# Ten filler matmuls and one reordered vector step at the start of an expert layer

**Trace summary.** The page is one execution under the profiler, slowest core; times in us unless marked ns, Lnnn a source line. Parts: engine busy times, 40 slices in busy tenths (PEclk is TensorE's granted clock), DMA queues, the critical chain, the costliest instruction groups (busy, mean ns, idle before and its releaser), DMA issues.

```text
span 503.8 us, 6121 instructions
## 1 busy us (share of the span) xinstructions
PE 434.5 (86%) x1754; PEld 252.8 (50%) x1756; DVE 336.8 (67%) x729; ACT 233.5 (46%) x377; POOL 63.8 (13%) x112
## 2 busy tenths in 40 slices
PE   4678596987969989999989999999997869899996
PEld 2533362544536565454554343444444546668785
DVE  0997989786656774233576589597848845775572
ACT  4988869567968552303124312232032115644431
POOL 5000000000010000000000000010140332374333
PEclk9679678998989999999999999999999988999999
DMA  8989400000000100000000000072010012013142
GB/s 281 295 258 385 187 0 0 1 0 1 0 3 0 55 2 0 1 0 1 1 2 0 0 1 0 31 251 59 25 43 1 17 48 59 29 44 87 58 122 69
DMA packets 25356, 30.44 MB, mean 60 GB/s; under 512 B 3267, under 2 KB 19856, under 8 KB 25320
## 3 DMA queue, kind: packets, MB, share of 16 engines
q1 hardware_dynamic: 22711, 26.56, 16.5%
q0 software_dynamic: 1568, 2.92, 1.7%
q10 hardware_dynamic: 1040, 0.52, 0.4%
HBM read 19.73 MB, written 10.26 MB: 60 GB/s over the span
## 4 chain that ended last, share of the span: by engine, by line
PE 49%; DVE 27%; ACT 10%; issue 10%; POOL 2%; DMA 1%; SPq 0%; DVEq 0%; POOLq 0%; ACTq 0%
PE bank L1365 8%; PE bank L1179 5%; DVE pr_ring L2145 4%; PE bank L1444 4%; PE bank L1428 3%; PE bank L1429 3%; PE bank L1140 3%; PE bank L1313 2%; PE bank L1029 2%; DVE y_units L1571 2%; DVE y_units L1582 2%; PE bank L1435 2%; DVE t_units L1577 2%; PE bank L1354 2%; DVE hr_ring L1949 2%
## 5 line engine op out<-in xcount | busy, mean ns | idle before, releaser
L1365 PE MATMUL bank<-pr_ring,hW 128*128 128x512 f32 (+3 forms) x198 | 93.8, 558 | 9.2 <-DVE pr_ring L2145 8.2
L2145 DVE SCALAR_TENSOR_TENSOR pr_ring<-adjT,regR,bank 128x512 f32<-128x512 f32 (+3 forms) x99 | 63.9, 680 | 27.5 <-PE bank L1354 26.2
L1365 PEld LDWEIGHTS bank<-pr_ring,hW 128*128 128x128 f32 (+1 forms) x198 | 33.4, 190 | 42.6 <-DVE pr_ring L2145 28.5
L1029 PE MATMUL bank<-y_units,msg 128*128 128x512 f32 (+3 forms) x66 | 34.3, 652 | 17.3 <-DVE y_units L1592 17.3
L1949 DVE TENSOR_TENSOR hr_ring<-hr_ring,bank 128x512 f32<-128x512 f32 (+1 forms) x48 | 29.4, 620 | 22.8 <-ACT hr_ring L822 18.7
L1140 PE MATMUL bank<-hr_ring,W2s 128*128 128x512 f32 (+1 forms) x96 | 44.3, 548 | 0.0
L822 ACT ACTIVATE hr_ring<-bank,b1c 128x512 f32<-128x512 f32 (+1 forms) x48 | 29.8, 629 | 15.7 <-PE bank L999 15.7
L997 PE MATMUL bank<-zhi,W1hi 128*128 128x512 f32 (+1 forms) x48 | 34.9, 726 | 0.1
L598 POOL DMA_INDIRECT xg<-rowx,slot x22 | 22.2, 1010 | 64.8 <-DVE slot L1703 58.2
L1029 PEld LDWEIGHTS bank<-y_units,msg 128*128 128x128 f32 (+1 forms) x66 | 13.7, 221 | 30.9 <-DVE y_units L1592 21.9
L604 POOL DMA_INDIRECT yg<-pr_ring,goes x23 | 22.1, 963 | 44.3 <-DVE pr_ring L2174 43.4
(11 more groups left out here) (356 smaller groups left out, 867.8 us busy)
## 6 DMA issues: line engine op xcount, KB each, us to landing
xg<-zeros SPq DMA_DIRECT2D x1, 6110.0 KB
wall<-in_w SPq DMA_DIRECT2D x2, 1364.0 KB
adjT<-in_adjT SPq DMA_DIRECT2D x1, 2560.0 KB
xblk<-xg SPq DMA_DIRECT2D x30, 65.0 KB, 1.8
adjT<-in_adjT SPq DMA_DIRECT2D x1, 1650.0 KB
adjT<-in_adjT SPq DMA_DIRECT2D x3, 512.0 KB, 5.7
adjT<-in_adjT SPq DMA_DIRECT2D x1, 1024.0 KB
W1f<-in_W SPq DMA_DIRECT2D x1, 1024.0 KB, 11.9
```

The source lines that it names most:

```text
L1029: mm = nc.tensor.matmul(B_GNN[:, 0:w], msg[0:r, j, :], y_units[0:r, g % RINGY, i, 0:w], start=(j == 0), stop=(j == T - 1))
L1365: nc.tensor.matmul(B_ACC[:, 0:w], hW[0:r, j, k * P:(k + 1) * P], ring[0:r, 0:w], start=(k == 0 and j == 0), stop=(k == K - 1 and j == T - ...
L2145: nc.vector.scalar_tensor_tensor(out=pr_ring[0:r, 4 + p % R_RING, 0:w], in0=adjT[0:r, j, cols(c)], scalar=g_col[0:r, j, k:k + 1], in1=B_F[ ...
```

**Timings so far.**

| | before |
|---|---|
| median of 3 runs | 506.44 us |
| profiled execution, its own time | 505.56 us |
| span of the profiled execution | 503.8 us |
| TensorE busy | 434.5 us (86%) |
| VectorE busy | 336.8 us (67%) |
| ScalarE busy | 233.5 us (46%) |
| mean granted TensorE clock | 0.954 of full |
| attention ends, last GRU's products | about 404 to 410 us |
| first expert block's first transposition | 412.43 us |

**Task.**

```python
x = x + _L0_gnn_ref(_layernorm(x), adj, ...)
x = x + _L0_ffn_ref(_layernorm(x)[None], ...)[0]
x = x + _L1_gnn_ref(_layernorm(x), adj, adj, ...)   # attention (3 heads), then a GRU cell
x = x + _L1_ffn_ref(_layernorm(x)[None], ...)[0]

def _gru_cell(x, hstate, Wih, Whh, bih, bhh):
    gi = x @ Wih.T + bih
    gh = hstate @ Whh.T + bhh
    ir, iz, inn = jnp.split(gi, 3, axis=1)
    hr, hz, hn = jnp.split(gh, 3, axis=1)
    r = jax.nn.sigmoid(ir + hr)
    z = jax.nn.sigmoid(iz + hz)
    n = jnp.tanh(inn + r * hn)          # the "middle step": r * hn + inn
    return (1.0 - z) * n + z * hstate   # the "blend"

def _L1_ffn_ref(x, router_w, w1, w2, w3):   # 8 experts, top 2, hidden 341
    ...
    h = jax.nn.silu(h1) * h3
    y = jnp.einsum('neh,ech->nec', h, w2)
    out = jnp.einsum('ne,nec->nc', gates, y)
```

**Change tried.** Behind the last GRU's products, and ahead of the wait for the block list, TensorE issues `keep(10)`. On VectorE the middle step of the last GRU moves from between the first two blocks' copies to a place ahead of both.

```diff
@@ experts() on TensorE
                 pe.wait_ge(s["tables_in"], 48 + 80)
                 last_gates()
+                keep(10)
                 pe.wait_ge(s["list_set"], 1)
@@ experts() on VectorE
                 link(nc.vector.memset(hbuf[:, :, 3 * HP - 1:3 * HP], 0.0))
+                gat_side(("mid", 1, C - 1))
                 block_turned(0)
-                gat_side(("mid", 1, C - 1))
                 block_turned(1)
```

**After the run.** Run time stayed within half a per cent, down by 0.48%.

The changed kernel takes 503.58 us (median of 20 runs, 502.12 to 505.9), the one before, run beside it, 506.07 us. The ratio is 0.9952, with a 95% interval of 0.9932 to 0.9972: faster by 0.48%, about 2.4 us (1.4 to 3.4 us). One of the 20 runs before took 634.57 us, and the ratio is that of the fast runs alone. The profiled execution has a span of 501.1 us, against 503.8 us before.

A forecast was written before the change was run, and what follows sets the result against it. The prediction took VectorE to set the pace behind the first block's multiplication and TensorE to bound the later blocks. 506.4 us minus 1.2 for the held clock, with 0 for the reordered step, gave 505.2 us, range 503.3 to 506.7.

The forecast's parts named there:

- The ten fillers end inside the wait and delay nothing: At the seam: ten products take 2.2 us within TensorE's 2.72 us wait, end near 411.9 and leave about 0.5 us idle.
- The clock will stay at full: Behind the seam's wait: with the fillers the granted TensorE clock stays at full, instead of 0.55 from 413 us.
- The way to the other side: Ten products don't suffice: the clock falls a little later, over denser work, costing up to 1 us, 507.4 us.
- The first block's two pairs of up products shrink by 0.6 us each, so its multiplication comes 1.2 us earlier: First block: each pair of up products shrinks by 0.6 us, bringing its silu and multiplication 1.2 us earlier.
- Then VectorE sets the pace, and what the second and third blocks save on TensorE turns into waiting for VectorE: Behind the first block's multiplication: VectorE's copy and five 0.50 us operations don't shorten, so only 1.2 us pass on.
- The reordered step is worth nothing: Last GRU's middle step on VectorE: ends earlier, but its result was already there before the blend's turn; worth 0.
- the gain behind the fillers: From the first block on: full clock brings 1.2 us, passed on to the GRU's result, last tile's routing and later blocks.
- faster by over 0.5%: Whole kernel: the outcome of a time lower by over 0.5%, given a chance of 0.17.

**Why the prediction came out as it did.**

**What caused the outcome.** Behind the attention and its GRU cell TensorE used to wait 2.72 us for the first expert block's rows, and the granted clock then fell to 1.2 GHz from 413.1 to about 419.9 us. Ten filler products in that wait kept it at 2.4 GHz, and the stretch from the last GRU's products to the last add became 2.01 us shorter (89.75 to 87.74 us). With the fillers alone it took 87.74 us as well; with the reordered vector step alone 89.56 us; with that step and three fillers, with which the clock fell, 89.57 us.

**"The ten fillers end inside the wait and delay nothing": right.** I had put them at 2.2 us with 0.5 us left. They ended 2.18 us behind the GRU's products, and 0.46 us were left before the DMA.

**"The clock will stay at full": right.** It read 1.00 in every microsecond of the seam, in all five executions with ten fillers in the wait. The way to the other side was that it falls all the same, a little later and over denser work, at up to 1 us more than before. With three fillers it did fall, but no later (3.1 us behind the GRU's products, 3.4 us before) and at no more than the cost of before.

**"The first block's two pairs of up products shrink by 0.6 us each, so its multiplication comes 1.2 us earlier": right.** It came 1.27 us earlier.

**"Then VectorE sets the pace, and what the second and third blocks save on TensorE turns into waiting for VectorE": this step missed.** It holds for the second block's multiplication, which gained the same 1.27 us. It does not hold for what follows. At the low clock TensorE was another 1.28 us late for the third block, so it began the last tile's mean, the first product on the way to that tile's routing, 0.89 us after VectorE had the GRU's add ready (421.12 against 420.23 us); after the change it began it 0.06 us behind the add. I had looked at the wait for VectorE and not at whether TensorE would arrive late itself. Six more fillers put 1.20 us of that back on TensorE just ahead of the third block, with nothing changed ahead of them, and cost 0.55 us up to the last block. That is most of the 0.74 us by which the gain exceeds the 1.27 us of the first block. The other 0.19 us I have not separated.

**"The reordered step is worth nothing": right as far as the traces reach.** Counting the tanh that follows it, its result was there 4 us before the blend's turn with the whole change, and 1 us before it with the fillers and the old order, so it only widened a slack. The timed medians favoured the whole change over the fillers alone by 1.6 us the first time (503.58 against 505.15 us) and by 0.7 us the second (504.93 against 505.63 us). The intervals of their ratios to the kernel before overlap both times.

**The sum.** 506.4 minus 1.2 gave 505.2 us; measured were 503.58 us, within the range of 503.3 to 506.7 us but near its lower end. The mis-sized term is the gain behind the fillers: 1.2 us forecast, 2.01 us found, which makes 0.8 of the 1.6 us between forecast and time. Another 0.3 us is the start of the sum: the kernel before took 506.07 us beside the changed one, and not 506.4. The measured gain of 2.4 us (1.4 to 3.4) holds the 2.01 us of the traces, and so does that of the same kernel run again, which took 504.93 us with a ratio of 0.9974 (0.9949 to 1.0000), 1.3 us faster. So that 503.58 us lay this low is in part the luck of the runs. What remains lies within the scatter of the part ahead of the seam: with identical instructions up to there, eight profiled executions ended the GRU's products between 408.9 and 411.9 us. I gave "faster by over 0.5%" 0.17; at 0.48% the time missed that line by little, and with the right size of the term I should have given it about a third.

**What to carry to other kernels.**

A short wait can cost more than its length: here it cost 2.72 us of waiting, which the fillers could not shorten, and 2.01 us more through the clock that fell behind it. The ten filler products paid because they ended before the awaited data came and held the clock; three of them bought nothing at all, so their number should be checked on the granted clock of the trace.

When an engine becomes faster over a stretch, ask at each later meeting point which side arrives last in the slow version. That the partner engine limits one block doesn't mean that it limits the next. And where a kernel's runs scatter by 1%, measure a change of 0.4% from the last common instruction to the end of the trace.

**What the runs showed of the hardware beside that.**

In two of the eight profiled executions, of programs that did not differ there from the others, one vector instruction took 2.60 us instead of 0.42 us. It is the operation that builds the matrix for the last block's join. The timeline of the whole change, run again:

```profile
490.49 2.60 DVE L2163 TENSOR_SCALAR joiner<-place_id,own 128x384 f32<-128x384 f32 x1
490.52 2.35 POOL L631 TENSOR_TENSOR answer<-x3tok,picked_y 128x1024 f32<-128x1024 f32 x1 [1.78 <-DMA picked_y<-yg]
...
493.57 0.54 PE L1435 MATMUL bank<-ident,hbuf 128*114 128x128 f32 x3 [0.27 <-DVE hbuf L2186]
```

and of the same program's first execution:

```profile
489.90 0.42 DVE L2163 TENSOR_SCALAR joiner<-place_id,own 128x384 f32<-128x384 f32 x1
490.02 2.52 POOL L631 TENSOR_TENSOR answer<-x3tok,picked_y 128x1024 f32<-128x1024 f32 x1 [2.11 <-DMA picked_y<-yg]
```

GpSimd's add starts when the results' DMA lands. Where it began 0.03 us behind the vector operation, that one lasted until just past GpSimd's end (493.09 against 492.87 us), VectorE's next multiplication came late, and TensorE waited for it: 0.65 us of the stretch. The execution with six more fillers shows the same pair, 2.60 and 2.35 us at a distance of 0.03 us. With a smaller add of GpSimd (128x384, 1.00 us) the same operation took 1.24 us in three executions, its record beginning 0.02 or 0.03 us ahead of the add's. Where GpSimd began 0.12 us behind, the vector operation took its 0.42 us and GpSimd 2.52 us, and nothing was lost. Between 0.10 and 0.20 us behind it was so in five executions, with GpSimd at 2.44 to 2.54 us; with the reordered step alone GpSimd began 0.35 us behind and took 2.36 us, and neither was longer. The Trainium skill, on the page "SBUF — State Buffer", section "Who interferes with whom", states that VectorE, in the modes that such an operation can enter, and GpSimd share a pair of ports, which one instruction holds to its end while the other is blocked. By that rule the traces agree in that one of the two was lengthened in seven of the eight executions. By its words whoever issues first gets the pair; here the instruction whose record began 0.03 us earlier was the one that lost it, so in the records the order of starts this close did not tell who won.
